# A causal mask moved from a TensorE product into VectorE's row maximum

### What is the reference?

```
xn = layernorm(x)
q, k, v = xn @ W_Q[h].T, xn @ W_K[h].T, xn @ W_V[h].T
scores = where(key <= query, q @ k.T * scale, -1e10)
p = softmax(scores)              # row max subtracted, exp, divided by the row sum
x = x + concat(p @ v) @ W_O.T + ffn(xn)
```

### What was edited?

The mask product is gone. A bf16 mask [128, 640], 512 columns of zeros and then the triangle, lies in SBUF, and the row maximum becomes one two-source operation: it writes (score + mask) * -1 back into the score tile in PSUM and keeps the minimum, which is the negated row maximum. For tiles of more than 512 keys, whose scores lie in two banks, the mask is read through a two-block view in which the first block meets only zeros. The exponential reads the negated scores with scale -1. To make room for the mask, GpSimd's small ternarisation of one weight tile per round works with fewer tiles: it compares in place, and waits for the store of the round before earlier.

```diff
-        mask_b = always.take("mask_b", [P, P], BF16)
-        ones = always.take("ones", [P, P])
+        mask = m.take("mask", [P, CH + P], BF16)
+        ones = m0.take("ones", [P, P])
...
+        def mask_view(i):
+            n = (i + 1) * P
+            if n <= CH:
+                return mask[:, CH + P - n:]
+            whole, v = mask[:], mask[:, CH - n // 2:]
+            return bass.AP(v.tensor, v.offset, [list(whole.ap[0]), [P, 2], [1, n // 2]])
...
-            link(nc.gpsimd.memset(mask_b[:], 0.0))
-            link(nc.gpsimd.affine_select(out=mask_b[:], in_=mask_b[:], compare_op=ALU.is_ge, fill=-1e10, base=0,
+            link(nc.gpsimd.memset(mask[:], 0.0))
+            link(nc.gpsimd.affine_select(out=mask[:, CH:], in_=mask[:, CH:], compare_op=ALU.is_ge, fill=-1e10, base=0,
                                          pattern=[[-1, P]], channel_multiplier=1))
...
-                        nc.gpsimd.tensor_scalar(above1[:], raw1[:], thr_now[:, 0, 0:1], None, ALU.is_gt).then_inc(tern1_step, 1)
+                        pool.wait_ge(tern1_out, 16 * u)
+                        pool.sem_inc(pool_waits, 1)
                         nc.gpsimd.tensor_scalar(below1[:], raw1[:], thr_now[:, 1, 0:1], None, ALU.is_lt).then_inc(tern1_step, 1)
+                        nc.gpsimd.tensor_scalar(raw1[:], raw1[:], thr_now[:, 0, 0:1], None, ALU.is_gt).then_inc(tern1_step, 1)
                         pool.wait_ge(tern1_step, 3 * u + 3)
-                        pool.wait_ge(tern1_out, 16 * u)
-                        nc.gpsimd.tensor_tensor(tern1_tile[:], below1[:], above1[:], ALU.subtract).then_inc(tern1_done, 1)
+                        pool.sem_inc(pool_waits, 1)
+                        nc.gpsimd.tensor_tensor(below1[:], below1[:], raw1[:], ALU.subtract).then_inc(tern1_done, 1)
...
-                nc.scalar.activation(prob_view(prob[s % 4], TILE[s]), score_view(sc[s % 2], TILE[s]), ACT.Exp,
+                nc.scalar.activation(prob_view(prob[s % 4], TILE[s]), score_view(sc[s % 2], TILE[s]), ACT.Exp, scale=-1.0,
                                      bias=nmax[:, s % 4:s % 4 + 1], accum_out=rsum[:, s % 4:s % 4 + 1]).then_inc(exp_done, 1)
...
             def row_max(u, s):
                 dve.wait_ge(s_ready, 2 * NT * u + s + 1)
                 i = TILE[s]
-                nc.vector.tensor_reduce(nmax[:, s % 4:s % 4 + 1], score_view(sc[s % 2], i), AX.X if i < 4 else AX.XY,
-                                        ALU.max, negate=True).then_inc(max_done, 1)
+                dve.sem_inc(dve_waits, 1)
+                nc.vector.tensor_tensor_reduce(score_view(sc[s % 2], i), score_view(sc[s % 2], i), mask_view(i), -1.0, 3e38,
+                                               ALU.add, ALU.min, nmax[:, s % 4:s % 4 + 1]).then_inc(max_done, 1)
...
-                b, k0, wd = w[-1]
-                mm(sc[s % 2][:, b, i * P - k0:i * P - k0 + P], ident_b[:], mask_b[:], start=False, stop=False)
```

More of the change, by code:

```diff
@@ L165, in transformer_kernel @@
         below1 = m.take("below1", [P, D], BF16)
-        above1 = m.take("above1", [P, D], BF16)
-        tern1_tile = m.take("tern1_tile", [P, D], BF16)
+        m.take("tables_rest", [P, 192])
         late = m.next
@@ L525, in store_tern1 @@
                 sp.wait_ge(tern1_done, t + 1)
-                sp.dma_start(tern_dram.ap()[:, bass.ds(t, 1), :], tern1_tile[:].rearrange("p (a d) -> p a d", a=1)).then_inc(tern1_out, 16)
+                sp.dma_start(tern_dram.ap()[:, bass.ds(t, 1), :], below1[:].rearrange("p (a d) -> p a d", a=1)).then_inc(tern1_out, 16)
             for c in range(NCH):
```

### What did one profiled run look like?

One profiled execution on the slowest core, in us unless ns is written; L12 is line 12 of the kernel. 1 busy time (PEld: TensorE's weight loads), 2 busy tenths in 40 slices (PEclk: granted clock), 3 DMA queues, 4 the chain that ended last, 5 costly groups with the idle time before them and its releaser, 6 DMA issues.

```text
span 725.5 us, 13873 instructions
## 1 busy us (share of the span) xinstructions
PE 682.6 (94%) x4418; PEld 601.2 (83%) x4418; DVE 523.3 (72%) x1164; ACT 379.9 (52%) x832; POOL 196.8 (27%) x305
## 2 busy tenths in 40 slices
PE   3699999999999999999999999999999878999997
PEld 2478888878888888888888878888888857999997
DVE  5776778667876777676778667876777889675774
ACT  3545646563765466455646563765466754232322
POOL 2323202310331133023202310331134184142313
PEclk9889999999999999999999999999999999999999
DMA  8400200010001001000100020000004109757330
GB/s 289 159 1 16 63 1 0 14 61 0 14 7 54 0 14 31 30 0 14 61 0 0 14 61 0 14 13 19 1 14 122 48 0 176 156 159 135 52 60 21
DMA packets 40253, 34.49 MB, mean 48 GB/s; under 512 B 4994, under 2 KB 39074, under 8 KB 39970
## 3 DMA queue, kind: packets, MB, share of 16 engines
q1 hardware_dynamic: 40226, 34.15, 18.3%
HBM read 24.18 MB, written 9.96 MB: 47 GB/s over the span
## 4 chain that ended last, share of the span: by engine, by line
PE 83%; DVE 10%; ACT 3%; issue 2%; POOL 1%; DMA 0%; DVEq 0%; ACTq 0%
PE gp L1437 11%; PE gp L1439 11%; PE gp L1438 11%; PE tp L1443 9%; PE sc L1492 6%; PE sc L1487 5%; PE sc L1488 5%; PE sc L1776 3%; PE gp L1443 3%; PE tp L1437 3%; PE tp L1439 2%; PE tp L1438 2%; PE tp L1561 2%; PE sc L1490 1%; PE gp L1551 1%
## 5 line engine op out<-in xcount | busy, mean ns | idle before, releaser
L695 POOL TENSOR_SCALAR prob<-prob,rinv 128x1024 f32<-128x1024 f32 (+7 forms) x128 | 95.9, 751 | 207.2 <-DVE rinv L1134 207.2
L856 ACT ACTIVATE prob<-sc,nmax 128x1024 f32<-128x1024 f32 (+7 forms) x128 | 95.4, 745 | 85.8 <-DVE nmax L1129 85.7
L1129 DVE TENSOR_REDUCE nmax<-sc 128x1 f32<-128x1024 f32 (+7 forms) x128 | 96.6, 755 | 53.8 <-PE sc L1492 52.7
L1443 PE MATMUL tp<-ident,prob 128*128 128x128 f32 x576 | 83.4, 274 | 4.1 <-DVE pT1l L1142 3.4
L1443 PEld LDWEIGHTS tp<-ident,prob 128*128 128x128 f32 x576 | 68.0, 141 | 12.7 <-DVE pT1l L1142 5.4
L865 ACT ACTIVATE pT1h<-tp 128x512 fp32r<-128x512 f32 (+3 forms) x128 | 59.4, 517 | 26.6 <-PE tp L1443 26.6
L1142 DVE TENSOR_TENSOR pT1l<-tp,pT1h 128x512 fp32r<-128x512 f32 (+3 forms) x128 | 69.2, 583 | 2.8 <-ACT pT1h L865 2.4
L1437 PE MATMUL gp<-pT1h,vh 128*128 128x512 f32 (+2 forms) x128 | 50.0, 390 | 0.7
L865 ACT ACTIVATE pT0h<-tp 128x512 fp32r<-128x512 f32 (+1 forms) x64 | 27.4, 439 | 41.2 <-PE tp L1443 40.9
L1439 PE MATMUL gp<-pT1h,vl 128*128 128x512 f32 (+2 forms) x128 | 46.0, 359 | 0.0
L1438 PE MATMUL gp<-pT1l,vh 128*128 128x512 f32 (+2 forms) x128 | 46.0, 359 | 0.0
(11 more groups left out here) (510 smaller groups left out, 2060.4 us busy)
## 6 DMA issues: line engine op xcount, KB each, us to landing
qk_scratch<-stagh SPq DMA_DIRECT2D x16, 256.0 KB, 3.1
st_q<-qk_scratch SPq DMA_DIRECT2D x16, 192.0 KB, 4.7
st_k<-qk_scratch SPq DMA_DIRECT2D x16, 192.0 KB, 5.3
raw_q<-in_L_attn_W_Q_dram SPq DMA_DIRECT2D x8, 256.0 KB, 2.7
raw_k<-in_L_attn_W_K_dram SPq DMA_DIRECT2D x8, 256.0 KB, 2.7
raw_v<-in_L_attn_W_V_dram SPq DMA_DIRECT2D x8, 256.0 KB, 3.1
raw_q<-in_L_attn_W_O_dram SPq DMA_DIRECT2D x8, 256.0 KB, 2.5
qk_scratch<-stagl SPq DMA_DIRECT2D x8, 256.0 KB, 3.3
```

Of the source, the lines that this page charges most:

```text
L695: nc.gpsimd.tensor_scalar(prob[s % 4][:, 0:w], prob[s % 4][:, 0:w], rinv[:, s % 4:s % 4 + 1], 1.0, ALU.mult, ALU.mult).then_inc(pn_done, 1)
L856: nc.scalar.activation(prob_view(prob[s % 4], TILE[s]), score_view(sc[s % 2], TILE[s]), ACT.Exp, bias=nmax[:, s % 4:s % 4 + 1], accum_out= ...
L1129: nc.vector.tensor_reduce(nmax[:, s % 4:s % 4 + 1], score_view(sc[s % 2], i), AX.X if i < 4 else AX.XY, ALU.max, negate=True).then_inc(max ...
L1443: last = nc.tensor.transpose(g[:, k * P:(k + 1) * P], b, idn)
```

### How fast was the old version?

| what | value |
|---|---|
| time, median of 3 | 727.43 us (727.24 to 728.15) |
| the profiled execution: time, span | 727.26 us, 725.5 us |
| mean granted TensorE clock | 0.988 of full speed |
| busy: PE, PEld, DVE, ACT, POOL | 94%, 83%, 72%, 52%, 27% |
| chain that ended last, by engine | PE 83%, DVE 10%, ACT 3%, issue 2%, POOL 1% |
| row maximum L1129 | x128, 96.6 us busy, mean 755 ns |
| exponential L856 | x128, 95.4 us busy, mean 745 ns |
| mask product L1490 | x128, median 230 ns, 40.9 to 559.3 us of the span |

### What was predicted before the run?

TensorE was taken to bound the kernel in the rounds where the change acts. Of 1.9 us a round saved, some 1.2 should remain, about 10 us over 8 rounds: 717.5 us, 8 times in 10 between 712.5 and 723.5.

### Did it help?

Run time went down by 0.85%.

The changed kernel takes 721.62 us (median of 4 runs, 720.19 to 723.24), the kernel before, beside it, 727.79 us (727.24 to 728.77). The ratio is 0.9915, 95% interval 0.9894 to 0.9936: 6.2 us faster, with 4.7 to 7.7 us inside the interval. The profiled execution is one of 723.24 us, with a span of 721.4 us.

What follows compares the result with a forecast made beforehand.

Steps and rivals of the forecast that it cites:

- TensorE's saving: On TensorE's queue, each mask product dropped saves 0.12 us: 15 us over 128 score tiles, 1.9 us a round.
- The mis-sized term: Of the 1.9 us a round saved on TensorE, some 1.2 should remain, about 10 us over 8 rounds.
- VectorE's price: On VectorE, same pass over the scores, plus accumulator read (0.08 us) and semaphore step: 0.1 to 0.2 us a tile.
- The place: At the end of the 16 steps, around four or five short tiles, the saving is lost to waits on VectorE's copies.
- The forecast's way to the other side: On VectorE, two-source reduction takes two cycles an element: 0.75 us more a tile, near 760 us; slower at all: 0.10.

### Why the prediction came true, and where its sum was off

The kernel works in 8 rounds of 16 steps, numbered from 0; a step writes one score tile and takes its softmax.

**TensorE's saving was sized rightly.** The mask product was priced at 0.12 us, by the distance of starts and not by the 0.23 us that it shows as its length, 1.9 us a round. Ten of the sixteen steps of a round became shorter by 0.10 to 0.13 us each, 1.23 us in sum, and with the product left out and the old row maximum kept two more did.

**The mis-sized term is what remains: 1.2 us a round was forecast, 0.74 was measured**, and so 10 us became 6.2 (721.62 against 727.79 us; 717.5 had been forecast, within 712.5 to 723.5).

**The step that failed is VectorE's price, in kind.** The forecast took it as time on VectorE, 0.1 to 0.2 us a tile for an accumulator read and a semaphore step, which would matter only where VectorE has no room left, around the last four or five short tiles. The read is longer than the 0.08 us it was put at, 0.14, and yet VectorE is held only 0.01 us longer a tile, because the next operation begins together with it. The price is lateness: the negated maximum reaches ScalarE 0.22 us later after the last score product, half of it (0.11 us, measured with that step alone) from the wait that now stands on an instruction of its own, the other half, by the difference of two traces, from the operation and its accumulator read. Behind it, in order, wait the exponential, ScalarE's copies and VectorE's copies, and TensorE stands still at several places in a round until one of them is done. With the new row maximum but the product put back the kernel took 732.25 us, 4.1 us slower than the kernel before (GpSimd's regrouped work is in it too, but is done 0.48 us before GpSimd's next multiplication can begin); with nothing but the semaphore step put ahead of the plain row maximum it took 729.64 us, 1.5 us slower.

**The place was half right.** The last three steps of a round gained nothing, of the four or five for which it was forecast. But more was lost at steps 2, 4 and 8: of 1.26 us a round that did not come (2.0 - 0.74) they lost 0.80, the last three 0.44. The most went at the first products with the values (step 8, +0.22 us) and at the transposes of step 4 (+0.16 us), in or right behind a stretch where VectorE was busy for 8.94 of 11 us. Free time on an engine did not tell whether its answer was awaited. That the time still fell inside the range is therefore partly luck: the forecast took off 0.7 us a round, all for the last steps, and the range was wide enough for the 1.26.

**The main cause of the outcome, in numbers.** TensorE bounds the kernel, and of 2.0 us of products a round (16 times 0.125) about 0.6 cannot be had, because without them TensorE waits for another engine's copy at four steps, with either row maximum: with the product left out and the plain row maximum kept the kernel took 716.49 us, 11.7 us less than before and not 16. Another 0.7 us a round, some 5 us in all, is lost to the later answer of the new row maximum. The rest, 0.74 us a round, is the gain.

**The forecast's way to the other side did not happen.** It was that the two-source pass, which also writes PSUM, takes twice as long. It runs at the rate of the plain reduction: for 1024 keys it took 1228 ns against 1220.

**The clock took a small share in the profiled executions.** At the last score tile the changed kernel is 4.9 us ahead (554.15 against 559.08 us), at the end of the span 4.1. In the first round its clock rose later; one stretch in the kernel before and in the changed one (length, the engines' busy us, granted clock):

```profile
42.60:45.00 2.40, 2.40 (x18) 2.14 (x17) 1.55 (x4) 1.49 (x3) 0.26 (x1) 0.99 0.00 0
```

```profile
42.60:45.00 2.40, 2.40 (x12) 2.34 (x12) 1.44 (x5) 1.55 (x3) 0.28 (x1) 0.52 0.01 3
```

In both kernels TensorE had been busy without a break in the 3 us from 39 to 42, at 0.50. At 0.52, close to the lower level of 1.2 GHz, it did 12 products in the stretch instead of 18. Behind the last score tile 15 us of the changed kernel (585 to 600) were granted 0.91, where the kernel before had 1.00 (590 to 605). The kernel before alone ran at mean clocks of 0.979 to 0.988, between 726.01 and 729.69 us. That accounts for some of the scatter, but not for the 5 us by which the changed kernel is slower than the one with the product left out and the plain row maximum kept: the runs of both had mean clocks of 0.980 to 0.983.

### What carries over to other kernels?

When work moves off the engine that bounds a kernel, count two prices on the engine that takes it: how long it is held (0.01 us a tile here), and how much later its answer comes (0.22 us); only the second mattered here. Look in the timeline for every wait of the bounding engine that ends on a chain through that answer, and expect the saving to vanish at those steps, even where they show no wait yet: before the change the copy of the values was just in time, and afterwards TensorE waited for it in every round. A wait that is moved onto an instruction of its own is not free on such a chain; it was 0.11 us here wherever VectorE stood waiting for the scores.

### What had not been expected of the hardware

- VectorE's accumulator read, 0.14 us long, and the operation after it begin at the same moment (both at 200.78 us), so that 128 reads, 18.2 us in sum, held VectorE only 0.01 us a tile longer. The Trainium skill, "VectorE: DVE Perf Modes", section "Two Vector instructions with no wait between them", says that an operation that also writes out its accumulator is two instructions, the main one and an accumulator read. The trace agrees: 128 reads of 142 ns stand beside 128 row maxima.
- A semaphore step ahead of an operation, with the wait on it, let the operation begin 0.11 us later after the product that it waited for (0.15 instead of 0.04 us), while VectorE had nothing else to do.
- The bf16 mask as a second source and the write back to PSUM cost the row maximum 8 ns at 1024 keys (1228 against 1220).
